# Low parts of the projections formed in PSUM by TensorE and copied by ScalarE

### What is the reference?

```
h = maximum(layernorm(x), 0)
x = x + L0(h)                    # attention over 100000 edges
...
def L0(h):
    q = (h[rows] @ qW)           # 6250 nodes, 96 wide, 4 heads
    k = (h[cols] @ kW)
    v = (h[cols] @ vW)
    scores = clip(einsum('ehd,ehd->eh', q, k), -10, 10)
    ...
```

### What was edited?

The subtraction on VectorE is taken out. TensorE multiplies the high parts by minus the identity and adds the product to what stands in PSUM; ScalarE then copies the rest to float16. The two products for each tile come after the next group's `tensor_rank` on TensorE, and the two copies stand on ScalarE ahead of its wait for that ranking. One more activation at the start of the kernel fills the minus identity.

```diff
-    def low(self, g):
-        k, v = self.k, self.k.v
-        v.wait_ge(k.q_hi.sem, k.q_hi.at(g + 1))
-        for of, hi, lo in self.places(g):
-            x = v.tensor_tensor(lo, of, hi, ALU.subtract)
-        x.then_inc(k.q_lo.sem, 1)
+    def leave(self, g):
+
+        k, pe = self.k, self.k.pe
+        pe.wait_ge(k.q_hi.sem, k.q_hi.at(g + 1))
+        for n, t in enumerate(self.tiles(g)):
+            pe.matmul(self.out[:, n, 0:D], self.minus[:], k.q2[:, t, 0:D], start=False, stop=True,
+                          skip_group_check=True)
+            x = pe.matmul(self.out[:, n, D:3 * D], self.minus[:], k.kv[:, t, 0, :], start=False, stop=True,
+                          skip_group_check=True)
+        x.then_inc(k.q_left.sem, 1)
+
+    def rest(self, g):
+        k, a = self.k, self.k.a
+        a.wait_ge(k.q_left.sem, k.q_left.at(g + 1))
+        for of, _, lo in self.places(g):
+            x = a.activation(lo, of, ACT.Copy)
+        x.then_inc(k.rest.sem, 1)
...
     def vector():
...
-            if turn >= 2:
-                projection.low(turn - 2)
...
-        projection.low(GROUPS - 1)
...
     def tensor():
...
             if turn:
                 tensor_rank(turn - 1)
+            if turn >= 2:
+                projection.leave(turn - 2)
             if turn < GROUPS:
                 tensor_count(turn)
...
+        projection.leave(GROUPS - 1)
...
     def scalar():
...
+        a.activation(projection.minus[:], k.ident[:], ACT.Copy, scale=-1.0).then_inc(k.minus_set.sem, 1)
...
             if turn:
+                if g:
+                    projection.rest(g - 1)
                 a.wait_ge(k.ranked.sem, k.ranked.at(g + 1))
...
+        projection.rest(GROUPS - 1)
         copy_rows(1, 0, 4, CHUNK * TURN[1])
```

More of the change, by code:

```diff
@@ L140, in signals @@
     k.lin_tr, k.lin_copied, k.lin_mm, k.lin_out = (k.sig(x) for x in ("lin_tr", "lin_copied", "lin_mm", "lin_out"))
-    k.x_plus, k.q_unit, k.q_unit_ps, k.q_root, k.q_scaled, k.q_per, k.q_hi, k.q_lo = (
-        k.sig(x) for x in ("x_plus", "q_unit", "q_unit_ps", "q_root", "q_scaled", "q_per", "q_hi", "q_lo"))
+    k.x_plus, k.q_unit, k.q_unit_ps, k.q_root, k.q_scaled, k.q_per, k.q_hi = (
+        k.sig(x) for x in ("x_plus", "q_unit", "q_unit_ps", "q_root", "q_scaled", "q_per", "q_hi"))
     k.bound_in, k.eps_in = k.sig("bound_in"), k.sig("eps_in")
+    k.minus_set, k.q_left, k.rest = Again(k, k.const_raw, 1), Again(k, k.ident_b, 1), Again(k, k.x_zero, 1)
     k.rows_t, k.rows_sb, k.kv_zero = (k.sig(x) for x in ("rows_t", "rows_sb", "kv_zero"))
@@ L569, in __init__ @@
         self.per_unit = k.buf(ctx, "q_per_unit", [P, 3], F32)
+        self.minus = k.buf(ctx, "minus_ident", [P, P], BF16)
         self.turned = k.bank(ctx, "q_turned")
@@ L638, in products @@
         if g:
-            pe.wait_ge(k.q_lo.sem, k.q_lo.at(g))
+            pe.wait_ge(k.rest.sem, k.rest.at(g))
         for n, t in enumerate(self.tiles(g)):
@@ L666, in end @@
         for e in (k.v, k.a, k.pe, k.pool, k.sp):
-            e.wait_ge(k.q_lo.sem, k.q_lo.at(GROUPS))
+            e.wait_ge(k.rest.sem, k.rest.at(GROUPS))
             e.wait_ge(k.q_per.sem, k.q_per.at(5))
@@ L890, in tensor @@
         projection.square_sums()
+        pe.wait_ge(k.minus_set.sem, k.minus_set.at(1))
         pe.wait_ge(k.ident_b.sem, k.ident_b.at(1))
```

### What did one profiled run look like?

The page is one execution under the profiler, slowest core; times in us unless marked ns, Lnnn a source line. Parts: engine busy times, 40 slices in busy tenths (PEclk is TensorE's granted clock), DMA queues, the critical chain, the costliest instruction groups (busy, mean ns, idle before and its releaser), DMA issues.

```text
span 3927.1 us, 125120 instructions
## 1 busy us (share of the span) xinstructions
PE 3845.7 (98%) x46633; PEld 3664.6 (93%) x46633; DVE 1713.9 (44%) x4348; ACT 1367.6 (35%) x4174; POOL 604.2 (15%) x728
## 2 busy tenths in 40 slices
PE   5999999999999999999999999999999998999999
PEld 5899999999856669999999999999999998999999
DVE  9999999999953324222222222222222222331211
ACT  5678888888731102222212222221222221111110
POOL 1056666666610000000000000000000000000000
PEclk9999999999999999999999999999999999999999
DMA  3089999999943334666665665566566665677675
GB/s 67 15 201 233 232 240 229 237 232 233 240 148 113 104 109 170 205 203 201 204 204 201 202 205 202 201 202 205 201 202 204 203 201 176 203 219 212 209 216 158
DMA packets 440700, 750.13 MB, mean 191 GB/s; under 512 B 200491, under 2 KB 332203, under 8 KB 440536
## 3 DMA queue, kind: packets, MB, share of 16 engines
q1 hardware_dynamic: 437738, 744.57, 62.8%
q0 software_dynamic: 1360, 2.79, 0.4%
q10 hardware_dynamic: 1438, 0.37, 0.0%
HBM read 621.77 MB, written 83.32 MB: 180 GB/s over the span
## 4 chain that ended last, share of the span: by engine, by line
PE 94%; DVE 5%; issue 1%; ACT 1%; DMA 0%; POOL 0%; SPq 0%; DVEq 0%; ACTq 0%; POOLq 0%
PE sum L1969 50%; PE sum L1583 20%; PE pk L1304 10%; PE pr L1327 7%; PE pq L1316 3%; PE pc L1340 2%; DVE onerank L871 1%; PE l L523 1%; DVE prodb L861 1%; DVE vals L854 0%; PE l L507 0%; PE rank_ps L954 0%; PE sum L1794 0%; DVE kv L661 0%; DVE far L849 0%
## 5 line engine op out<-in xcount | busy, mean ns | idle before, releaser
L1969 PE MATMUL sum<-u,ring 128*128 128x192 f16 x12005 | 994.0, 246 | 0.0
L1969 PEld LDWEIGHTS sum<-u,ring 128*128 128x128 fp8e4 x12005 | 992.8, 98 | 0.7 <-issue 0.4
L1969 PE MATMUL sum<-y,ring 128*128 128x192 f16 x11662 | 962.9, 246 | 0.0
L1969 PEld LDWEIGHTS sum<-y,ring 128*128 128x128 fp8e4 x11662 | 962.2, 98 | 0.0
L1583 PE MATMUL sum<-u,ring 128*128 128x385 f16 (+1 forms) x4802 | 607.6, 287 | 8.1 <-issue 5.2
L1583 PEld LDWEIGHTS sum<-u,ring 128*128 128x128 fp8e4 x4802 | 435.1, 98 | 169.6 <-issue 8.7
L1978 DVE TENSOR_TENSOR z<-lo,sum 128x96 f32<-128x96 f32 x441 | 112.0, 254 | 991.0 <-ACT lo L1993 990.4
L1304 PE MATMUL pk<-kv,hT 128*128 128x192 f16 x4900 | 485.8, 246 | 2.3 <-DVE hT L1196 2.3
L1304 PEld LDWEIGHTS pk<-kv,hT 128*128 128x128 f16 x4900 | 410.0, 99 | 2.7 <-DVE hT L1196 2.6
L1386 ACT ACTIVATE kvs<-pk 128x384 f32<-128x384 f32 x735 | 304.1, 437 | 114.4 <-PE pk L1304 98.7
L1993 ACT ACTIVATE lo<-sum 128x96 f32<-128x96 f32 x441 | 110.6, 251 | 656.0 <-PE sum L1969 655.8
(11 more groups left out here) (261 smaller groups left out, 3071.8 us busy)
## 6 DMA issues: line engine op xcount, KB each, us to landing
ring<-adjacency_t SPq DMA_DIRECT2D x490, 800.0 KB, 4.3
ring<-adjacency SPq DMA_DIRECT2D x147, 896.0 KB, 5.0
rows<-slot_rows_d SPq DMA_DIRECT2D x249, 320.0 KB, 4.0
adjacency<-row SPq DMA_DIRECT2D x49, 800.0 KB, 4.9
adjacency_t<-col SPq DMA_DIRECT2D x49, 800.0 KB, 4.7
col<-row SPq DMA_TRANSPOSE x245, 4.3
X<-H POOLq DMA_DIRECT2D x7, 336.0 KB, 5.6
X<-in_x_dram SPq DMA_DIRECT2D x6, 336.0 KB, 5.7
```

The costliest lines, as they stand in the source:

```text
L1969: m = pe.matmul(ps[r][:, 0:2 * D], w[:, t // 2, :, t % 2], n["this"][:, t, 0:2 * D], start=t == 0, stop=t == TILES - 1)
```

### How long did it take before?

| what | value |
|---|---|
| median of three runs | 3929.26 us |
| span of the profiled execution | 3927.1 us |
| busy over the span: TensorE, VectorE, ScalarE | 98%, 44%, 35% |
| 100 to 140 us: TensorE, VectorE, ScalarE busy | 38.35, 40.00, 27.57 us of 40 |
| granted TensorE clock, 100 to 140, 140 to 180, 180 to 220 us | 1.00, 0.96, 0.87 |
| mean of one high copy on ScalarE (`L654`): q, then k and v | 312, 481 ns |
| mean of one subtraction on VectorE (`L661`): q, then k and v | 348, 545 ns |
| first `tensor_count`, first product of the attention (`L1304`) on the chain | 38.63, 207.36 us |

### Faster or slower?

New time over old: 1.0045, so close to no change.

| | before | after |
|---|---|---|
| median of four runs | 3928.67 us | 3946.26 us |
| lowest and highest | 3926.71, 3930.02 us | 3945.65, 3947.70 us |
| ratio, 95% interval | | 1.0045 (1.0033 to 1.0057) |
| span of the profiled execution | 3927.1 us | 3944.3 us |
| 100 to 140 us: VectorE busy | 40.00 us | 31.10 us |

The kernel is 17.6 us slower. The four runs of the kernel before are the three above and one more of 3926.71 us. VectorE was freed as intended, but each turn of bucketing is 0.85 us longer. The chain of waits of after shows one turn whole, from the last six placings of one to the next. Columns are start in us, duration in us, and what held the chain.

The account below looks back on a forecast made before the run. Bucketing was taken as bound by two equally long cycles, VectorE's and ScalarE with TensorE. About 0.9 us more over 23 turns gives 21 us, less some 2 us at decoding, about 19 us net: 3948 us, range 3940 to 3957 us.

Parts of the forecast that it names:

- freeing VectorE buys almost nothing: Bucketing: removing VectorE's 0.73 us of subtractions per turn gains almost nothing, as the ScalarE and TensorE cycle is just as long.
- ScalarE's idle time can't hide the copies: Bucketing: ScalarE's 1.93 us idle can't take about 0.6 us of copies, which wait for products behind the ranking.
- The size of a turn: Bucketing: products of 0.25 to 0.35 us and copies of about 0.6 us lengthen a turn by about 0.9, to 7.1 us.
- 2 us would come back where VectorE decodes the slots near the end of bucketing: End of bucketing, slot decoding: VectorE's slack gives back some 2 us of the added time.
- nothing later absorbs the delay: Attention behind bucketing: it starts later by the added time and nothing absorbs that, about 19 us net.

### Why was the prediction right, and where its terms missed?

**Main cause.** The change makes ScalarE wait, ahead of its copy of the ranks, for products that TensorE issues only behind the ranking. That lays the products and the copies end to end in the cycle that sets the length of a turn: 0.25 us and 0.60 us, 7.05 us a turn instead of 6.20. That is why the kernel is 17.6 us slower. It is shown by three kernels. With the same products moved into the middle of the ranking, so that they end before it does, a turn took 6.43 us and the kernel 3932.83 us; with the copies alone (no products) it took 3927.99 us, with the products alone (no copies on ScalarE) 3928.44 us, against 3928.77 us for the kernel before and 3946.26 us with the change.

**That freeing VectorE buys almost nothing: right, and now measured.** The subtractions held VectorE for 0.73 us of each turn, and VectorE was busy 40.00 us of 40. Yet without them, with ScalarE's copies fitted into its idle time and no products, the turn went from 6.20 to 6.19 us. Two cycles whose lengths differ by about 0.01 us ran side by side: VectorE's own work, and ScalarE's ranks and rows of `onerank`, TensorE's placing, TensorE's ranking. The row to read was the one in which TensorE waited 0.28 us for ScalarE's rows just ahead of the ranking: a wait that recurs each turn on a chain that VectorE's operations are not part of. A third path is as long to within about 0.1 us. The copies of the ranks release VectorE's rows of `onerank` and then `prodb`, and `tensor_rank` waits for `prodb` before it begins. In the kernel before `prodb` ended at 129.09 us and the ranking began at 129.19; with the copies alone it was 128.21 and 128.31. The subtractions stood ahead of VectorE's wait for the ranks, so the time of theirs that came free became idle time in that wait (0.62 us with the copies alone) and did not shorten this path. Whether this path alone would have held the turn was not tested. The Trainium skill, "Perfetto Trace Analysis", section "Identifying the Most-Contended Engine", says to improve first the engine with the highest occupancy, on VectorE measured by its busy share. Here VectorE was full and relieving it gave 0.01 us a turn; the measurement decides. The Trainium skill, "Perfetto Trace Analysis", section "Optimization Strategy", says to look next for the gaps on the chosen engine and the semaphores behind them. VectorE, busy 40.00 us of 40, had none to follow; the gap that told was TensorE's 0.28 us.

**That ScalarE's idle time can't hide the copies: right.** ScalarE had 1.93 us idle in each turn, more than three times what the copies need. All of it lies ahead of the ranking's end, and with the products behind the ranking the copies could not start before that. With the products in the middle of the ranking the same copies ran in this idle time and 0.92 us of it was left.

**The size of a turn: 0.9 us forecast, 0.85 measured.** The four products took 0.24 us more wait (forecast 0.25 to 0.35), the copies 0.60 us (forecast about 0.6). By the Trainium skill, "TensorE: Matmul & The Clock Gate", section "Wait — 56ns, not 53.3ns?", products at full clock follow each other in their columns divided by 2.4 GHz plus about 2.5 ns, which gives an estimate of 0.25 us for two of 96 and two of 192 columns; the trace agrees, with 0.25 us from the start of the first product to the start of what follows them (121.04 to 121.29) and 0.27 us on the chain.

**That 2 us would come back where VectorE decodes the slots near the end of bucketing: wrong.** This is the term that failed, and no row stood behind it. From the copy of the ranks ahead of the first decoding to the next one it was 10.66 us before (169.08 to 179.74) and 11.51 us after (185.96 to 197.47): 0.85 us more, as in any other turn. VectorE decodes in its program order behind its rows of `onerank`, which themselves wait for the ranks, and the next ranking waits for `prodb`, which VectorE makes behind the decoding. The chains of before and after have the last long operation of the decoding:

```profile
174.74 1.21 DVE rows L824
...
191.62 1.20 DVE rows L834
```

Both start 5.66 us after the copy of the ranks, `prodb` starts 6.77 us after it in both, and the next ranking 7.90 and 7.89 us. Up to there nothing was gained; the 0.85 us come behind that ranking. VectorE's idle time in earlier turns can't be saved up for it.

**That nothing later absorbs the delay: off by 2.8 us between the two profiled executions.** The first product of the attention came 20.03 us later (227.39 against 207.36), the end 17.2 us later. The 20.03 us are accounted for by the starts of the ranks' copy: 19 turns went from 117.80 to 134.34 us, 16.54 more; the decoding turn 0.85, the three behind it 2.57; the turn ahead of them all 0.39; what is left is -0.32 in the start and the tail. Of the 2.8 us returned, 2.54 are TensorE's clock, in two places. In the first, the clock fell behind a wait before the change and did not after it. PE rows of before, the same 196 products twice, the first behind the wait:

```profile
1086.88 34.24 PE L1583 MATMUL sum<-u,ring 128*128 128x385 f16 x196 [2.10 <-ACT u L1753]
...
1121.37 32.59 PE L1583 MATMUL sum<-u,ring 128*128 128x385 f16 x196
```

And of after:

```profile
1106.73 32.58 PE L1601 MATMUL sum<-u,ring 128*128 128x385 f16 x196 [0.62 <-ACT u L1771]
```

That is 34.24 - 32.58 = 1.66 us. The wait was shorter after the change because the 49 products ahead of it took 11.07 us instead of 9.58; in both executions the 196 began 11.68 us after the start of those 49. The second place is behind a wait of 10.8 us in both, where the clock came back earlier after the change:

```profile
3318.55 172.55 PE L1969 MATMUL sum<-u,ring 128*128 128x192 f16 x2058
...
3336.46 171.67 PE L1987 MATMUL sum<-u,ring 128*128 128x192 f16 x2058
```

The same products took 0.88 us less. Each of these is one execution, and 25 runs of the kernel before alone spread from 3926.07 to 3930.93 us, so it is not shown that the change moved the clock in either place.

**The total is closer than its terms.** A turn forecast 0.05 us too long adds 1 us over 23 turns, the return of 2 us that didn't come takes 2 off, and the 2.8 us that did come back add 2.8: together 1.8 us too much, where single terms were off by more. That the forecast of 3948 us (3940 to 3957) lay so close to the 3946.26 us measured is in that part luck.

### What carries over to other kernels?

An engine that is busy without a gap need not be all that sets the pace: look for a wait that recurs every turn on a chain that leaves that engine out. If that chain is as long as the engine's own work, relieving the full engine alone buys nothing. Look also at whether the work taken out stands ahead of a wait of that engine, since its time may only turn into waiting there. Idle time on the engine that gets the work is worth something only if the inputs of the work are ready in it; when work moves to two engines in a row, place the first half so that it ends early enough for the second half to fit into what is left of the idle time. When little moves in one turn, measure the period from one start to the next over many turns; terms outside the loop (here 2 and 2.8 us) are guesses of another quality.

### What did the runs show of the hardware?

The moment at which TensorE's clock falls or comes back shifts unchanged code by one to two microseconds (1.66 and 0.88 us above). Windows of the kernel before, start and end, busy us (count) of PE, PEld, DVE, ACT and POOL, then the granted clock; the first two lie behind the 10.8 us wait, the last two behind the 2.10 us wait:

```profile
3318.00:3321.00 3.00, 2.98 (x18) 2.84 (x19) 0.00 (x0) 0.59 (x1) 0.00 (x0) 0.50 0.00 0
3321.00:3324.00 3.00, 3.00 (x22) 2.84 (x20) 0.00 (x0) 0.00 (x0) 0.00 (x0) 0.52 0.00 0
...
1089.00:1091.00 2.00, 2.00 (x8) 0.94 (x7) 1.91 (x4) 1.96 (x3) 0.15 (x1) 0.50 1.09 348
1091.00:1094.00 3.00, 3.00 (x18) 1.68 (x16) 2.91 (x5) 2.44 (x4) 1.76 (x1) 0.90 1.09 352
```

The kernel after at the same distance behind the 10.8 us wait as the second of these windows, and behind its 0.62 us wait:

```profile
3338.90:3341.90 3.00, 3.00 (x33) 2.94 (x31) 0.00 (x0) 0.00 (x0) 0.00 (x0) 0.82 0.00 0
...
1109.00:1111.00 2.00, 2.00 (x14) 1.18 (x12) 1.91 (x4) 1.96 (x3) 0.30 (x1) 1.00 1.10 350
```

0.50 is the lower of the two levels, 1.2 GHz, and 1.00 is 2.4 GHz; the shares between are mixtures in a window. The traces with the copies alone, with the products alone and with the products moved have the same code behind waits of 1.81, 1.81 and 1.82 us, and their 196 products took 32.58 to 32.59 us. Why the clock fell behind 2.10 us in the one execution, and whether it does so in every run of the kernel before, isn't settled by one trace each. The clock also fell within bucketing, where TensorE had waited less than half a microsecond at a time: in the kernel after it was 1.00 at 128.4 to 131.4 us and 0.58 at 134.4 to 137.4 us, and two of the 19 turns took 7.27 us instead of 7.05, one of them from 129.14 to 136.41 us.

```profile
128.40:131.40 3.00, 3.00 (x62) 2.54 (x59) 1.96 (x3) 2.86 (x12) 0.00 (x0) 1.00 0.00 0
134.40:137.40 3.00, 3.00 (x66) 2.97 (x63) 1.29 (x2) 1.59 (x7) 0.00 (x0) 0.58 0.03 5
```
